# Up products of the expert tiles with weights as the stationary side, copied to a fixed place

### What is the reference?

```python
x = x + jnp.tanh(g_xattn[0]) * _L0_xattn_ref(_layernorm(x), ctx, ctx, mask, Wq, Wk, Wv)   # 8 x 256 x 256, 16 heads
x = x + jnp.tanh(g_ffn[0]) * _L0_ffn_ref(_layernorm(x), Wg, W1, W2, W3)

def _L0_ffn_ref(x, Wg, W1, W2, W3):          # E = 8 experts, top 2, D = 256, H = 512
    logits = jnp.einsum('bsd,de->bse', x, Wg)
    top_vals, top_idx = jax.lax.top_k(logits, TOP_K)
    probs = jax.nn.softmax(top_vals, axis=-1)
    weights = jnp.einsum('bsk,bske->bse', probs, jax.nn.one_hot(top_idx, E))
    for e in range(E):
        u = jnp.einsum('bsd,dh->bsh', x, W1[e])
        v = jnp.einsum('bsd,dh->bsh', x, W2[e])
        h = u * jax.nn.sigmoid(u) * v
        out = out + jnp.einsum('bsh,hd->bsd', h, W3[e]) * weights[..., e][..., None]
```

### What was edited?

The main tiles' up products are turned round. Blocks of 128x128 of W1 and W2 become the stationary side and the transposed rows the moving side (128 columns), so that U, V and `hid` come out with the hidden dimension on the partitions, and `hid` is the stationary side of the down product as it is. The transposes of `hid` and ScalarE's copy of them go away. The weights of a tile's expert are copied from the register's address to a fixed buffer `w_up` (two parities): W1's 128x1024 by ScalarE, W2's by VectorE, two tiles ahead. The sigmoid now waits for U alone. The early tiles stay as they were.

```diff
-        hidT = sb("hidT", [P, 2, H])
+        w_up = sb("w_up", [P, 2, 2, KC, H])
...
+            def bring_w1(j, par, first=False):          # ScalarE
+                if first:
+                    act.wait_ge(expert_made, 1)
+                    act.wait_ge(w_exp, 16 * 3 * E)
+                else:
+                    act.wait_ge(u_full, j - 1)
+                e = act.value_load(expert[0:1, bass.ds(j, 1)], min_val=0, max_val=E - 1)
+                act.activation(w_up[:, par, 0, :, :].rearrange("p k h -> p (k h)"),
+                               w1_sb[:, bass.ds(e * (KC * H), KC * H)], ACT.Copy).then_inc(w1_near, 1)
...
             def sigmoid(j, par):
-                act.wait_ge(uv_full, j + 1)
+                act.wait_ge(u_full, j + 1)
...
                     j = 2 * i + par
+                    bring_w1(j + 2, par)
                     copy_rows(j + 2, par)
-                    copy_hidden(j, par)
                     sigmoid(j + 1, 1 - par)
...
+            def bring_w2(j, par, first=False):          # VectorE
+                if first:
+                    dve.wait_ge(expert_made, 1)
+                    dve.wait_ge(w_exp, 16 * 3 * E)
+                else:
+                    dve.wait_ge(uv_full, j - 1)
+                e = dve.value_load(expert[0:1, bass.ds(j, 1)], min_val=0, max_val=E - 1)
+                dve.tensor_copy(w_up[:, par, 1, :, :].rearrange("p k h -> p (k h)"),
+                                w2_sb[:, bass.ds(e * (KC * H), KC * H)]).then_inc(w2_near, 1)
+
+            bring_w2(0, 0, first=True)
+            bring_w2(1, 1, first=True)
...
                     j = 2 * i + par
+                    bring_w2(j + 2, par)
                     hidden(j + 1, 1 - par)
                     result(j, par)
...
-            def up(j, par, e, half):                    # TensorE
+            def up(j, par, half):
...
-                for k in range(KC):
-                    ins = pe.matmul(dst[par][:, :], rowsT[:, par, k * P:(k + 1) * P],
-                                    w[:, bass.ds(e * (KC * H) + k * H, H)], start=k == 0, stop=k == KC - 1)
+                pe.wait_ge(near, j + 1)
+                for c in range(HC):
+                    for k in range(KC):
+                        ins = pe.matmul(dst[par][:, c * P:(c + 1) * P], w_up[:, par, half, k, c * P:(c + 1) * P],
+                                        rowsT[:, par, k * P:(k + 1) * P], start=k == 0, stop=k == KC - 1)
+                ins.then_inc((u_full, uv_full)[half], 1)
...
-                    ins = pe.transpose(ps_H[:, k * P:(k + 1) * P], hid[:, par, k * P:(k + 1) * P], ident[:, :])
-                ins.then_inc(h_full, 1)
...
-                    ins = pe.matmul(ps_Y[par][:, 0:D], hidT[:, par, k * P:(k + 1) * P],
+                    ins = pe.matmul(ps_Y[par][:, 0:D], hid[:, par, k * P:(k + 1) * P],
                                     w3_sb[:, bass.ds(e * (HC * D) + k * D, D)], start=k == 0, stop=k == HC - 1)
```

More of the change, by code:

```diff
@@ L233, in flamingo_moe @@
         ps_U, ps_V = bank[0:2], bank[2:4]
-        ps_X, ps_H, ps_Y = bank[5], bank[4], bank[6:8]
+        ps_X, ps_Y = bank[5], bank[6:8]
         def halves(ap):
@@ L289, in flamingo_moe @@
         x_full, x_out = sem("x_full"), sem("x_out")
-        uv_full, sig_made, u_used, hid_made = sem("uv_full"), sem("sig_made"), sem("u_used"), sem("hid_made")
-        h_full, h_out = sem("h_full"), sem("h_out")
+        w1_near, w2_near = sem("w1_near"), sem("w2_near")
+        u_full, uv_full, sig_made, u_used, hid_made = sem("u_full"), sem("uv_full"), sem("sig_made"), sem("u_used"), sem("hid_made")
         y_full, y_made, y_free = sem("y_full"), sem("y_made"), sem("y_free")
@@ L297, in flamingo_moe @@
         FREE_A, FREE_S, FREE_PROBS, FREE_T, FREE_PROBST, FREE_O, FREE_L = QT, 2, NSM, 1, 2, 1, 1
-        FREE_ROWS, FREE_X, FREE_UV, FREE_H, FREE_Y, FREE_YB = RB, 1, 2, 1, 2, 1
+        FREE_ROWS, FREE_X, FREE_UV, FREE_Y, FREE_YB = RB, 1, 2, 2, 1
         CONSTS_ATTN, CONSTS = 5, 17
@@ L703, in _ @@
             rows_early(4)
+            bring_w1(0, 0, first=True)
+            bring_w1(1, 1, first=True)
             sigmoid_early(4)
@@ L708, in sigmoid @@
             def sigmoid(j, par):
-                act.wait_ge(uv_full, j + 1)
+                act.wait_ge(u_full, j + 1)
                 act.activation(sig[:, par, :], ps_U[par][:, :], ACT.Sigmoid).then_inc(sig_made, 1)
-            def copy_hidden(j, par):
-                act.wait_ge(h_full, j + 1)
-                act.activation(hidT[:, par, :], ps_H[:, :], ACT.Copy).then_inc(h_out, 1)
             def copy_rows(j, par):
@@ L720, in _ @@
             act.sem_inc(x_out, FREE_X)
-            act.sem_inc(h_out, FREE_H)
             copy_rows(0, 0)
@@ L729, in _ @@
                     j = 2 * i + par
+                    bring_w1(j + 2, par)
                     copy_rows(j + 2, par)
-                    copy_hidden(j, par)
                     sigmoid(j + 1, 1 - par)
             for j in range(LOOPED, TILES - 2):
+                bring_w1(j + 2, j % 2)
                 copy_rows(j + 2, j % 2)
-                copy_hidden(j, j % 2)
                 sigmoid(j + 1, (j + 1) % 2)
-            second, last = TILES - 2, TILES - 1
-            copy_hidden(second, second % 2)
+            last = TILES - 1
             sigmoid(last, last % 2)
-            copy_hidden(last, last % 2)
         @block.vector
@@ L1133, in hidden @@
                 dve.wait_ge(u_used, j + 1)
+                dve.wait_ge(uv_full, j + 1)
                 dve.tensor_tensor(hid[:, par, :], ps_V[par][:, :], hid[:, par, :], ALU.mult).then_inc(hid_made, 1)
@@ L1149, in _ @@
             for j in range(LOOPED, TILES - 1):
+                if j + 2 < TILES:
+                    bring_w2(j + 2, j % 2)
                 hidden(j + 1, (j + 1) % 2)
@@ L1487, in rows_in @@
                 ins.then_inc(x_full, 1)
-            def up(j, par, e, half):
-                w, dst = ((w1_sb, ps_U), (w2_sb, ps_V))[half]
+            def up(j, par, half):
+                near, dst = ((w1_near, ps_U), (w2_near, ps_V))[half]
                 if half == 0:
@@ L1494, in up, with down @@
                     pe.wait_ge(x_out, FREE_X + j + 1)
-                for k in range(KC):
-                    ins = pe.matmul(dst[par][:, :], rowsT[:, par, k * P:(k + 1) * P],
-                                    w[:, bass.ds(e * (KC * H) + k * H, H)], start=k == 0, stop=k == KC - 1)
[L1498 to L1502, removed]
+                pe.wait_ge(near, j + 1)
[4 more added lines that the diff above has]
+                ins.then_inc((u_full, uv_full)[half], 1)
+            def down(j, par, e):
+                pe.wait_ge(y_made, j + 1)
                 pe.wait_ge(hid_made, FREE_UV + j + 1)
                 for k in range(HC):
-                    ins = pe.transpose(ps_H[:, k * P:(k + 1) * P], hid[:, par, k * P:(k + 1) * P], ident[:, :])
-                ins.then_inc(h_full, 1)
[L1508 to L1511, removed]
-                    ins = pe.matmul(ps_Y[par][:, 0:D], hidT[:, par, k * P:(k + 1) * P],
+                    ins = pe.matmul(ps_Y[par][:, 0:D], hid[:, par, k * P:(k + 1) * P],
                                     w3_sb[:, bass.ds(e * (HC * D) + k * D, D)], start=k == 0, stop=k == HC - 1)
@@ L1517, in _ @@
             rows_in(0, 0, 0)
-            up(0, 0, tile_expert(0), 0)
+            up(0, 0, 0)
             hidden_in_early(4)
             rows_in(1, 1, 0)
-            up(0, 0, tile_expert(0), 1)
+            up(0, 0, 1)
             down_early(4)
@@ L1525, in _ @@
                     j = RB * i + u
-                    e_up, e_down = tile_expert(j + 1), tile_expert(j)
-                    up(j + 1, 1 - u % 2, e_up, 0)
+                    e_down = tile_expert(j)
+                    up(j + 1, 1 - u % 2, 0)
                     rows_in(j + 2, (u + 2) % RB, i + (u + 2) // RB)
-                    hidden_in(j, u % 2)
-                    up(j + 1, 1 - u % 2, e_up, 1)
+                    up(j + 1, 1 - u % 2, 1)
                     down(j, u % 2, e_down)
             for j in range(LOOPED, TILES - 1):
-                e_up, e_down = tile_expert(j + 1), tile_expert(j)
-                up(j + 1, (j + 1) % 2, e_up, 0)
+                e_down = tile_expert(j)
+                up(j + 1, (j + 1) % 2, 0)
                 if j + 2 < TILES:
                     rows_in(j + 2, (j + 2) % RB, (j + 2) // RB)
-                hidden_in(j, j % 2)
-                up(j + 1, (j + 1) % 2, e_up, 1)
+                up(j + 1, (j + 1) % 2, 1)
                 down(j, j % 2, e_down)
             last = TILES - 1
-            hidden_in(last, last % 2)
             down(last, last % 2, tile_expert(last))
```

### What did one profiled run look like?

One profiled execution on the slowest core, in us unless ns is written; L12 is line 12 of the kernel. 1 busy time (PEld: TensorE's weight loads), 2 busy tenths in 40 slices (PEclk: granted clock), 3 DMA queues, 4 the chain that ended last, 5 costly groups with the idle time before them and its releaser, 6 DMA issues.

```text
span 484.1 us, 9215 instructions
## 1 busy us (share of the span) xinstructions
PE 454.8 (94%) x2692; PEld 308.0 (64%) x2693; DVE 280.1 (58%) x973; ACT 238.5 (49%) x529; POOL 154.3 (32%) x160
## 2 busy tenths in 40 slices
PE   6999999999999889998889899999999999999981
PEld 5766777777777667675458565656666666666651
DVE  5488989899988979987695122222222333333220
ACT  2488887878877768977221222222222222222220
POOL 4210212121311202633223344444444444444331
PEclk9999999999999989999999999999999999999997
DMA  5957564737375353601121222232322222223221
GB/s 180 314 181 200 187 213 170 230 141 236 123 209 191 126 168 136 215 23 58 63 22 25 42 44 45 43 45 44 49 45 46 45 50 43 44 43 43 33 23 22
DMA packets 36596, 50.40 MB, mean 104 GB/s; under 512 B 3921, under 2 KB 22993, under 8 KB 36561
## 3 DMA queue, kind: packets, MB, share of 16 engines
q1 hardware_dynamic: 29024, 39.60, 25.2%
q0 software_dynamic: 7536, 10.36, 13.7%
HBM read 23.73 MB, written 9.44 MB: 69 GB/s over the span
## 4 chain that ended last, share of the span: by engine, by line
PE 56%; DVE 3%; issue 2%; ACT 1%; DMA 1%; POOLq 0%; POOL 0%; DVEq 0%; ACTq 0%
PE bank L1496 25%; PE bank L1512 11%; PE bank L1505 3%; PE bank L1249 3%; PE bank L1353 3%; PE bank L1365 2%; PE bank L1263 2%; PE bank L1486 2%; PE bank L1464 1%; PE bank L1236 1%; PE bank L1179 1%; DMA out_rows<-y,scatter_row 1%; PE bank L1321 1%; DVE probs L803 1%; PE bank L1298 1%
## 5 line engine op out<-in xcount | busy, mean ns | idle before, releaser
L1496 PE MATMUL bank<-w_sb,rowsT 128*128 x272 | 128.7, 595 | 1.4 <-ACT rowsT L718 0.7
L608 ACT ACTIVATE probs<-probs,neg_max 128x256 f32<-128x256 f32 x256 | 114.1, 503 | 11.7 <-DVE neg_max L803 11.1
L1132 DVE TENSOR_TENSOR hid<-bank,sig 128x512 f32<-128x512 f32 x34 | 23.5, 691 | 142.5 <-ACT sig L710 142.5
L803 DVE CUSTOM_DVE_ANT_0 probs<-bank,penalty 128x256 f32<-128x256 f32 x256 | 95.9, 418 | 11.2 <-PE bank L1236 6.0
L552 POOL DMA_INDIRECT out_rows<-y,scatter_row x34 | 53.5, 1575 | 105.4 <-DVE y L1139 102.4
L1249 PE MATMUL bank<-ident,probs 128*128 128x128 f32 x512 | 79.8, 281 | 0.0
L1496 PEld LDWEIGHTS bank<-w_sb,rowsT 128*128 128x128 f32 x272 | 48.4, 190 | 38.2 <-issue 36.9
L1249 PEld LDWEIGHTS bank<-ident,probs 128*128 128x128 f32 x512 | 60.2, 144 | 16.9 <-issue 9.9
L1512 PEld LDWEIGHTS bank<-w_sb,hidT 128*128 128x128 f32 x272 | 51.6, 190 | 22.2 <-issue 16.9
L1512 PE MATMUL bank<-w_sb,hidT 128*128 x272 | 64.4, 379 | 0.9 <-ACT hidT L714 0.9
L718 ACT ACTIVATE rowsT<-bank 128x256 f32<-128x256 f32 x34 | 13.0, 383 | 99.2 <-PE bank L1486 99.2
(11 more groups left out here) (198 smaller groups left out, 544.5 us busy)
## 6 DMA issues: line engine op xcount, KB each, us to landing
w_sb<-in_L_ffn_W SPq DMA_DIRECT2D x24, 512.0 KB, 6.4
k_stack<-k_parts SPq DMA_DIRECT2D x32, 256.0 KB, 2.5
q_stack<-q_parts SPq DMA_DIRECT2D x32, 256.0 KB, 2.5
c_in<-in_ctx SPq DMA_DIRECT2D x8, 256.0 KB, 6.1
x_in<-in_x SPq DMA_DIRECT2D x8, 256.0 KB, 3.0
out_rows<-x_res SPq DMA_DIRECT2D x8, 256.0 KB, 2.2
xn_rows<-xn_b SPq DMA_DIRECT2D x8, 256.0 KB, 2.1
mask_in<-in_mask_BxS_ik SPq DMA_DIRECT2D x8, 128.0 KB, 4.1
```

Of the source, the lines that this page charges most:

```text
L608: ins = act.activation(probs[:, n % NSM, t, :], probs[:, n % NSM, t, :], ACT.Exp, bias=neg_max[:, n % NSM, t:t + 1], scale=-1.0)
L803: ins = dve.tensor_tensor_reduce(out=probs[:, n % NSM, t, :], in0=score_bank(b_par, n)[:, t * S:(t + 1) * S], in1=penalty[b_par][:, t, :], ...
L1132: dve.tensor_tensor(hid[:, par, :], ps_U[par][:, :], sig[:, par, :], ALU.mult).then_inc(u_used, 1)
L1496: ins = pe.matmul(dst[par][:, :], rowsT[:, par, k * P:(k + 1) * P], w[:, bass.ds(e * (KC * H) + k * H, H)], start=k == 0, stop=k == KC - 1)
```

### How fast was the old version?

| | before |
|---|---|
| time, median of 3 | 486.31 us |
| profiled execution, its own time | 485.92 us |
| its span in the profile | 484.1 us |
| TensorE matmul busy | 454.8 us (94%) |
| TensorE weight load busy | 308.0 us (64%) |
| VectorE busy | 280.1 us (58%) |
| ScalarE busy | 238.5 us (49%) |
| GpSimd busy | 154.3 us (32%) |

### What did the forecast say?

The prediction took the kernel from 270 us on to be bound by TensorE. It summed 486.3 - 9 (tiles) - 1.7 (end), a little rounded up for waits in the loop, to 476.5 us, range 473 to 483.

### Faster or slower?

Faster: a run takes 2.8% less time than it did.

The changed kernel takes 472.63 us (472.33 to 472.95, 4 runs) against 486.23 us (485.35 to 486.97, 4 runs) for the kernel before: a ratio of 0.9724, 95% interval 0.970 to 0.9747. It is 13.6 us faster; 9.8 were forecast, and 472.63 lies 0.37 us under the lower bound of 473. The span of its profiled execution is 470.6 us (472.33 us its own time), 13.5 us under that of before.

The account below looks back on a forecast made before the run.

Parts of the forecast that it names:

- the gain in the tiles: Main tiles: four 0.44 us transposes gone, turned up products 0.11 to 0.24 us dearer; net 0.20 to 0.33 us per tile, about 9.
- The price of a short pass: Turned up products: 0.111 to 0.115 us per pass with its own weight load, so 32 passes take 3.55 to 3.68 us.
- The way to a slower kernel that the prediction named: Loop: short pass 0.125 us rather than 0.113, 32 passes 4.0, tile 5.94, time 488.5 us; chance of slower 0.10.
- the length of a tile: Kernel before, steady stretch: TensorE's up passes, down passes and transposes add up to 5.82 us per tile, over 34 tiles.
- waits in the loop: Changed kernel's loop: a small allowance, the forecast time being a little rounded up for such waits; no separate size given.
- the end: Kernel's end: last down product, begun at 472.15 before, can start near 470.0; another 1.7 us less once transposes are counted.
- the first copies: Ahead of the main tiles: VectorE's first two weight copies lie in its 2.83 us wait for the table.
- The sum: Whole kernel: 486.3 - 9 - 1.7, a little rounded up, giving 476.5 us.
- room for theirs: Main tiles: weight copies, estimated at about 1 us each per tile, fit the idle of ScalarE and VectorE.

### Why the prediction missed, and where it was right

**What made the kernel faster.** TensorE has no rest in the expert tiles, so a tile takes what its passes take. Four transposes of the gated product, 0.44 us, are gone from each of 33 tiles, and turning the up products costs 0.14 us of that: a tile takes 5.52 us instead of 5.82. That is 9.85 us of the 13.5 that the two spans differ. With the transposes put back into the changed kernel, their output unread, it took 486.84 us, 14.2 more than the 472.63 us of the changed kernel (beside them the kernel before took 485.80 and 486.23 us). The reasoning was right here: the gain in the tiles was forecast as 0.20 to 0.33 us each, about 9 in all, and measured 0.30 and 9.85.

**The price of a short pass was read from the right rows.** The prediction took 0.111 to 0.115 us for a pass with its own 128x128 weight load from the routing products, where 64 passes of 68 columns need 7.10 us. Sixteen passes of 128 columns take 1.78 to 1.79 us, 0.1115 each. A pass of 68 columns and one of 128 cost the same, so it is not the number of columns that sets the pace; that the weight load sets it is inferred from this. The Trainium skill, "TensorE: Matmul & The Clock Gate", section "Step-by-step: what each phase is for", describes such an overlap: the next stationary side is loaded while the current product runs, each through its own read port. This trace agrees with the overlap: a down pass of 256 columns starts every 0.216 us with a load of 0.190 us beside it. That there are two read ports no run here shows. The way to a slower kernel that the prediction named, 0.125 us per short pass, did not occur.

**What was missed: the stalls of the loop.** The prediction took the length of a tile, 5.82 us, from inside the loop's body, and held it for all 34 tiles; it even rounded the new time up for waits in the loop. The kernel before lost 0.29 to 0.41 us at each of the six turns of TensorE's loop and 0.49 us at its entry, 2.57 us together, and the changed kernel loses nothing there. That is the step that failed: the loop's turns and entry were put at nothing on the gain side. Of the 3.7 us that the forecast of 9.8 fell short of the 13.5 between the spans, it is the largest part. The cause takes two things at once. First, ahead of each down product the kernel before waited for ScalarE's copy of the transposed product, and TensorE's sequencer (the part that reads the program and hands instructions to the array) stood there until the copy ended, 0.5 us before the first weight load of the down product. Second, behind the branch at the turn lay two register loads of 0.30 us each with register work of 0.15 us after each, and an address to compute: 2.1 us from the branch to the next weight load, more than the passes still queued lasted. Taking the register work down was enough by itself: with one load moved behind the up products the kernel before had turns of 5.82 us (6.11 to 6.23 without that), and with nothing but the copies to a fixed place likewise; both ran 2 to 3 us faster (483.00 and 483.54 us against 485.80), and the distance over the tiles shrank by 2.06 us. Without the wait two loads do not stall either: the changed kernel with a second register load kept its 5.52 us at the turns. With transposes, copy, wait and second load put back into it, its turns were 6.19 to 6.21 us beside tiles of 5.96. The transposes do not account for that by themselves: put back alone, they left the branch 0.9 us ahead of the down product's weights, and with copy and wait it was 0.2 us ahead. A run with transposes and two loads but no wait was not made. The 0.49 us at the loop's entry went the same way: from the first up product of the main tiles to the first down product in the loop it is 10.50 us in the kernel before, 10.01 with the load moved and 9.99 with the copies alone. The changed kernel shows it too: with a second load it lost 0.33 us at the entry (5.85 us instead of 5.52) and nothing at the turns, and only the entry lies behind a down product that still waits for ScalarE's copy, that of the last early tile.

**What was over-rated: the end.** The prediction gave 1.7 us for the last down product, which could start earlier. It did, but the end gave 0.49 us. The program's last scatter waits until the scatter before it has landed, and the end is tied to the last tile but one: its down product began 15.85 us before the end before and 15.36 us after. With the last down product done twice in the changed kernel that distance was 15.37 us. The prediction looked at when TensorE ends and not at what waits behind it; the chain of waits of the kernel before already led past the last tile's products. The 0.49 us come, to within 0.04, from a shorter landing (3.46 us instead of 3.83) and from a result that begins 2.00 us after its down product instead of 2.16, as it no longer stands behind the last tile's gated product on VectorE.

**The rest.** The two profiled executions differ by 0.56 us before the first main tile, where only the first copies of weights were added. Such a difference comes without them too: with nothing but the one register load moved, the rows of the first main tile were transposed at 267.71 us instead of 268.68. The sum forecast 10.7 us, rounded to 9.8; measured are 9.85 for the shorter tiles, 2.57 for the loop, 0.49 for the end and 0.59 for the rest. That the end was rated 1.2 us too high made up for part of the missing loop term and brought the number nearer; that is luck. The tiles did not start later for the first copies, and ScalarE and VectorE had room for theirs (1.06 and 0.70 us per tile).

### What carries over to other kernels?

In a stream that an engine runs without rest, count its passes: a stage is worth what its passes take. A small pass with a weight load of its own can be priced from another product in the trace with such a load, even of another width: here 68 and 128 columns cost the same 0.111 us, while 256 columns took 0.216. Measure a loop's length over its turns and not within its body, and read what the sequencer has to do behind the branch and which wait keeps it from running ahead. At the end follow the chain of waits past the compute engine before giving a gain there any value.

### What did the runs show of the hardware that was not expected?

- TensorE's sequencer runs ahead of the array, and a wait for another engine's late result takes this lead away. In the changed kernel with a second register load it passed the branch 0.9 us before the first down pass had its weights and hid about 2.3 us of register work (from the branch at 339.6 to the last wait ahead of the next product at 341.9). In the kernel before, with the wait for ScalarE's copy, it reached the branch at 344.8, 0.2 us after the first down pass's weight load had begun, and 2.1 us of register work left 0.29 to 0.41 us open.
- One register load and what belongs to it costs TensorE's sequencer about 0.8 us (two loads start at 345.2 and 346.0), the branch 0.21 us. The Trainium skill, "Advanced Engine Details and Errata", section "Control Flow Timing", gives a compare-and-branch about 108 ns; the trace of the kernel before has 213 ns for the one shown and a median of 208 ns over the loop's seven, and 76 ns for the last one, which leaves the loop. The trace decides.
- Ten runs each of the kernel before with the copies alone and with the moved load were spread over 4 us, those of the kernel before itself over less than 2 us. A profiled execution among the longer ones (485.64 us, with the copies alone) was 2.4 us late before the expert tiles began. What sets that was not tried.
